# Issue order of the combine-weight store among the weight loads, and the order of the last expert weighings

## The diff under test

The store stands behind piece 13 of the load order (the fourteenth, counted from 0), and pieces 14, 15 and 16 follow it ahead of the wait for the store. At the end VectorE weighs quad 19 before the low part of quad 17 and before quad 18; the waits on `gm` count by the new order.

```diff
-BEFORE_C = 17
-BESIDE_C = 0
+BEFORE_C = 14
+BESIDE_C = 3
+
+WEIGHED = [quad for quad in range(QUADS) if quad < LAST - 1] + [LAST, LAST - 1]
+
+def weighed(quad):
+    return WEIGHED.index(quad) + 1
@@ ScalarE, hi(quad)
-                act.wait_ge(s["gm"], quad + 1)
+                act.wait_ge(s["gm"], weighed(quad))
@@ VectorE
-            for quad in range(QUADS):
+            for quad in range(LAST - 1):
                 weigh(quad)
                 if quad >= 1 and not full(quad - 1):
                     lo(quad - 1)
                 for i in split_after(quad):
                     split_lo(i)
-            lo(QUADS - 1)
+            weigh(LAST)
+            lo(LAST - 2)
+            weigh(LAST - 1)
+            lo(LAST)
@@ TensorE, down(quad) of a full quad
-                    pe.wait_ge(s["gm"], quad + 1)
+                    pe.wait_ge(s["gm"], weighed(quad))
```

## The computation

```python
logits = x @ router_w.T + expert_bias[None, :]
probs = jax.nn.sigmoid(logits)
top_w, top_idx = jax.lax.top_k(probs, TOP_K)            # TOP_K = 8
top_w = top_w / (jnp.sum(top_w, axis=-1, keepdims=True) + 1e-09)
top_w = top_w * ROUTED_SCALE
combine = zeros((T, 160)).at[arange(T)[:, None], top_idx].set(top_w)
h1 = silu(einsum('th,eih->eti', x, w_gate))             # up, every expert
h1w = h1 * combine.T[:, :, None]                        # weigh
routed = einsum('eti,ehi->th', h1w, w_down)             # down
shared = silu(x @ w_gate_shared.T) @ w_down_shared.T
x = x + gb * (routed + shared)
```

## Where the time went without the edit

| | before |
|---|---|
| time, median of 3 runs | 94.77 us (93.86 to 95.74) |
| profiled execution's own time | 94.56 us |
| its span, slowest core (core 5) | 92.5 us (all cores 90.2 to 92.5) |
| PE busy | 86.7 us (94%) |
| DVE busy | 76.0 us (82%) |
| ACT busy | 64.9 us (70%) |
| granted TensorE clock, in tenths | 9 or more in every slice |

### One profiled run, no edit

One profiled execution on the slowest core, in us unless ns is written; L12 is line 12 of the kernel. 1 busy time (PEld: TensorE's weight loads), 2 busy tenths in 40 slices (PEclk: granted clock), 3 DMA queues, 4 the chain that ended last, 5 costly groups with the idle time before them and its releaser, 6 DMA issues.

```text
span 92.5 us, 1857 instructions; the slowest of 8 cores (90.2 to 92.5 us)
## 1 busy us (share of the span) xinstructions
PE 86.7 (94%) x668; PEld 71.0 (77%) x668; DVE 76.0 (82%) x141; ACT 64.9 (70%) x122; POOL 15.6 (17%) x48
## 2 busy tenths in 40 slices
PE   5989999999999999999999799999999999997880
PEld 3657857889869977778898488888889898885670
DVE  4296889998968999999009999999999999999531
ACT  2388579879899899999960497979977884040410
POOL 7099935990300000000000000000000000000000
PEclk9999999999999999999999999999999999999999
DMA  1898999999899999791289998989999886810001
GB/s 21 224 192 227 262 329 309 285 340 358 269 296 298 280 335 340 221 364 46 35 335 280 267 230 273 321 331 321 285 365 337 252 213 200 211 67 0 0 0 57
DMA packets 7817, 21.68 MB, mean 234 GB/s; under 512 B 1089, under 2 KB 2818, under 8 KB 7810
## 3 DMA queue, kind: packets, MB, share of 16 engines
q1 hardware_dynamic: 7664, 21.45, 76.6%
q10 hardware_dynamic: 146, 0.13, 0.4%
HBM read 21.31 MB, written 0.26 MB: 233 GB/s over the span
## 4 chain that ended last, share of the span: by engine, by line
DMA 44%; DVE 29%; issue 10%; SPq 7%; PE 5%; ACT 1%; DVEq 0%
DMA wg<-w_dram 31%; DVE s_all L808 14%; DVE g_l L816 7%; DMA combine<-cT 7%; DMA c_all<-combine 6%; DVE wg L627 4%; DVE wd_l L627 3%; PE bank L1069 2%; ACT g_h L597 1%; PE bank L855 1%; PE bank L856 1%; PE bank L857 1%; SPq L327 1%; SPq L326 1%; SPq L324 1%
## 5 line engine op out<-in xcount | busy, mean ns | idle before, releaser
L808 DVE TENSOR_TENSOR s_all<-s_all,c_all 128x1024 f32<-128x1024 f32 x16 | 19.5, 1225 | 4.8 <-DMA c_all<-combine 4.8
L581 ACT ACTIVATE s_all<-bank 128x512 f32<-128x512 f32 x40 | 21.9, 612 | 1.7 <-PE bank L857 1.3
L855 PE MATMUL bank<-x_h,wg 128*128 128x256 f16 x80 | 21.9, 273 | 0.7 <-DVE wg L627 0.7
L857 PE MATMUL bank<-x_l,wg 128*128 128x256 f16 x80 | 21.8, 273 | 0.0
L856 PE MATMUL bank<-x_h,wg 128*128 128x256 f16 x80 | 21.8, 273 | 0.0
L597 ACT ACTIVATE g_h<-s_all 128x1024 f16<-128x1024 f32 x10 | 10.6, 1063 | 13.2 <-DVE s_all L808 13.1
L1069 PE MATMUL bank<-s_all,wd 128*128 128x256 f32 x80 | 18.9, 379 | 0.0
L1069 PEld LDWEIGHTS bank<-s_all,wd 128*128 128x128 f32 x80 | 14.5, 190 | 1.7
L816 DVE SCALAR_TENSOR_TENSOR g_l<-s_all,g_h 128x1024 f16<-128x1024 f32 x10 | 12.2, 1224 | 1.1 <-ACT g_h L597 1.1
L855 PE MATMUL bank<-g_h,wd_h 128*128 128x256 f16 (+1 forms) x40 | 10.5, 267 | 0.8 <-DVE g_l L816 0.8
L627 DVE SCALAR_TENSOR_TENSOR wg<-wg 128x1024 f16<-128x1024 f32 x9 | 11.0, 1221 | 0.0
(11 more groups left out here) (271 smaller groups left out, 132.1 us busy)
## 6 DMA issues: line engine op xcount, KB each, us to landing
c_all<-combine SPq DMA_DIRECT2D x16, 512.0 KB, 7.0
wg<-w_dram SPq DMA_DIRECT2D x10, 512.0 KB, 7.1
wd<-w_dram SPq DMA_DIRECT2D x10, 512.0 KB, 7.8
s_all<-mats_dram SPq DMA_DIRECT2D x4, 128.0 KB, 4.8
s_all<-mats_dram SPq DMA_DIRECT2D x1, 385.0 KB, 5.9
rsd<-rsgT_dram SPq DMA_DIRECT2D x1, 288.0 KB, 7.5
s_all<-mats_dram SPq DMA_DIRECT2D x1, 256.0 KB, 5.3
res<-x_dram SPq DMA_DIRECT2D x1, 192.0 KB, 3.2
```

Source lines behind the costliest of these rows:

```text
L581: a(s_slot(quad, duo % 2 * 2 * T, 2 * T), U[duo % URING][:], ACT.Silu, scale=1.0 / ES).then_inc(s["s_done"], 1)
L808: e.tensor_tensor(s_slot(quad), s_slot(quad), c_all[:, k % CRING], ALU.mult).then_inc(s["gm"], 1)
L855: mm(dst, lh, rh, start=start, stop=False)
L857: return mm(dst, lh, rl, start=False, stop=stop)
```

## On the chip

The edit saved 1.2% of the run time.

| | before | after |
|---|---|---|
| time, median | 94.23 us (93.86 to 95.74, 6 runs) | 92.92 us (92.69 to 93.16, 6 runs) |
| ratio | | 0.9881, 95% interval 0.9844 to 0.9918 |
| profiled execution's own time | 94.56 us | 92.72 us |
| its span, slowest core | 92.5 us (core 5; all 90.2 to 92.5) | 90.7 us (core 5; all 90.0 to 90.7) |
| DVE idle before the first broadcast-weighed quad, core 5 | 4.78 us | 2.09 us |

The changed kernel is 1.2% faster. The medians moved by 1.31 us, and the executions of the changed kernel lie within 0.5 us of each other where those of before were spread over 1.9 us. Medians are over all executions, slow ones too, while ratios leave those out; this matters most for the 92.91 us of both parts together further down, which is 92.82 without an execution of 108.08 us whose cores 4 to 7 had 0.82 to 0.85 of the clock.

What follows compares the result with a forecast made beforehand. TensorE's own chain was to set the end once its three waits for VectorE behind the store were gone: 94.77 less 1.47 (0.71, 0.48 and 0.28) gives 93.3 us, between 92.2 and 94.6.

Steps and rivals of the forecast that it cites:

- the store's place: Store issued once its row copy is done, about 3.5 us earlier; VectorE restarts 2 to 3.5 us earlier, near 46.
- three recorded waits: TensorE waiting for VectorE behind the store: 0.71 us at 53.33, 0.48 at 84.42, 0.28 at 87.91; all should go.
- the lead: VectorE's restart after the first broadcast read, 2 to 3.5 us earlier and kept; only TensorE's shorter waits count as gain.
- The order of the last weighings: At the end, ScalarE makes quad 19's high part beside VectorE, removing 1.12 us VectorE idle; adds little, alone 0.28 us.
- The other side: Store and first reads slow each other among the pieces, piece 14 comes late; VectorE restarts at 48.6 or later, 95.0 us.

Runs made afterwards that it cites:

- both parts together: The changed kernel itself, store moved and last weighings reordered, run on one chip with the store alone: 92.91 us, ratio 0.9878 to the kernel before.

## Looking back

### Why the prediction was right, and where its sum was not

**The forecast.** 93.3 us, from 94.77 less 1.47 us; 92.92 were measured, 1.31 us under the median of the kernel before over all runs (94.23), ratio 0.9881 (0.9844 to 0.9918). The direction, the most likely class (within 2%) and the range held. The 94.77 it started from was a median of three and lay 0.5 us over the later median of six.

**The main cause, which held: the store's place.** The store of the combine weights is issued before three bulk loads instead of after them, so VectorE gets its first broadcast weights earlier and TensorE no longer waits for VectorE. The prediction said that this restarts VectorE 2 to 3.5 us earlier, and that only TensorE's waits for VectorE are worth anything. The store moved from 36.98 to 33.75 us, VectorE from 48.64 to 46.23, and TensorE's three recorded waits vanished (core 5). With the store moved alone the kernel took 92.93 us, with both parts 92.91 on the same chip, against 94.23 before: so the store's place carries the gain that the time shows. TensorE needs 60.91 us from the first logits matmul to the last transpose when it waits for nobody; the eight cores of the kernel before took 61.04 to 63.00, those of the changed one 60.90 to 61.01.

**That the lead isn't the gain, which held.** 2.41 us of lead gave 2.09 us on core 5 and much less elsewhere (core 4: 1.82 us of lead, 0.14 us of gain). Twenty more matmuls (2.19 us) brought the kernel before to 63.22 us on its cores at full clock and the changed one to 63.10: where TensorE has more to do, a late first read costs next to nothing. In the changed kernel with that load a core whose VectorE restarted only at 48.37 us took 63.17.

**The step that missed: the number and the price of the gaps.** The prediction counted three waits of TensorE and summed their idle time in the trace, 0.71 + 0.48 + 0.28 = 1.47 us. On core 5 the three places cost 1.01 + 0.64 + 0.45 = 2.10 us, by the distances between the same products in both traces. A recorded gap starts at the modelled end of the matmul before it, 0.27 us after its start, though the next could have followed after 0.11: so 0.16 us of each gap are hidden under the record. The other 0.12 us are a fourth wait for VectorE, at 51.14 us, so short that it shows no idle time at all. The idle time recorded before a matmul is thus not what the wait costs, though the section on the profile before took it so. The Trainium skill says of roofline estimates, in Perfetto Trace Analysis, section Identifying the Most-Contended Engine, that matmul busy time is not a good measure, because the matmuls are pipelined. This trace agrees that busy time misleads: TensorE showed 4.00 busy us from 48 to 52 us, and lost 0.12 us in there.

**Why the median moved less than that.** The metric is the slowest of eight cores, and what made a core slow was the landing of the first reads, which scattered: restarts from 45.69 to 48.64 us in one execution, and up to 1.16 us more of waiting for a later read. The profiled execution was a little worse than the usual one (94.56 us against the median of 94.23), and its own time fell by 1.84 us (94.56 to 92.72), the medians by 1.31. Too small a price, taken from a core worse than the usual slowest one, gave nearly the right number; that agreement is partly luck.

**The order of the last weighings.** VectorE now weighs the last quad (19) before it makes the low part of quad 17. The prediction gave this little beside the store, and 0.28 us alone. Beside the store it gave 0.13 us of the stretch (61.04 to 60.91) and nothing that the time resolves; alone 94.25 us against 94.26. Alone, TensorE's wait ahead of quad 19 went and the one ahead of quad 17 stayed. There the prediction overlooked that quad 19's weighing needs the last broadcast read, and now stands ahead of quad 17's low part: with the order alone, VectorE waited 0.17 to 1.14 us for that read on three of the four cores at full clock, and TensorE's gap ahead of quad 17's product was 0.52 to 1.07 us on them.

**The other side that didn't come.** It was feared that the read, in the stream of weight loads, would land no earlier. It did become slower: 8.5 us from the issue of the reads to VectorE's restart, against 5.6 with only the other reads beside it, where the prediction had taken about 7. But it was issued 5.27 us earlier (37.75 against 43.02). The store's own way, from its issue to that of the reads, was 4.0 us against 6.0, with three weight loads now behind it instead of ahead. The Trainium skill, DMA: Bandwidth & Descriptors, section Rules for kernel authors, advises to issue a transfer early, compute, and wait on its semaphore late; here it is three bulk loads that stand between the store and its wait, and the DMA share from 42 to 46 us rose from 0.15 to 0.89.

### What to carry to other kernels

A small transfer whose result is read back belongs at the point of the queue where its data is ready, with bulk transfers between it and its wait, if these have slack: in the changed kernel no engine waited for a weight load, while VectorE still waited 2.09 us for the first read on core 5. Price it by the gaps of the bounding engine, not by the idle time of the engine that waits first, and price a gap by the distance between the same two instructions with and without it, as the recorded idle time leaves out 0.16 us of each gap, and the whole of a shorter wait. Before moving a step ahead in an engine's order, look at what the moved step itself waits for. With a metric of the slowest of eight cores, look at all eight: here the gain was the removal of the scatter, and it ended at the length of TensorE's own work, 60.91 us.

### What the runs showed of the hardware that was not expected

The same kernel, with the store moved alone, took 93.89 us on one chip (0.9957 of the kernel before there) and 92.93 on another (0.9888). On the first, cores 4 to 7 had mean clocks of 0.97 to 0.99 in nearly every execution, cores 0 to 3 had 0.995 to 1.000. In the profiled execution with the store alone, cores 4 and 5 had 0.81 from 41 to 44 us, and their stretches were 61.82 and 61.88 us against 61.04. This is neither full speed nor 1.2 GHz: matmuls of 256 columns stood 0.13 us apart, at full speed 0.11. Cores 0 and 6 of that execution were as busy, with 4.00 us of every 4 from 28 to 48 us, and kept 1.00, so what lowers the clock stays open.

A kernel without gaps felt such a chip in full: in the kernel before with twenty more matmuls the slowed cores took 64.08 to 64.45 us against 63.22. The kernel before itself may hide a part of it in its waits, as its median was the same on both chips, 94.26 and 94.23 us; no run tested that alone.
